# A graph attention kernel: queries spread two slots ahead, gathers held three steps back, and a block's later stages laid out over more slots

## The chip, the cores and the metric

The kernel runs on one core of a Trainium2 chip, as one program. The metric is the device time of one execution in microseconds (us). The kernel before took 2049.64 us as the median of 3 runs (2038.73, 2049.64 and 2051.2).

## The reference: what is computed

One layer of graph attention over 6250 nodes and 200000 edges, sorted by target node, with 8 heads of 16 columns, then a residual sum and a normalisation of each node's row:

```
q, k, v = x @ Wq + bq, x @ Wk + bk, x @ Wv + bv        # 6250 x 128 each
scores  = sum(q[dst] * k[src]) / 4 + edge_attr @ We + be   # per edge and head
e       = exp(scores - max of the scores of the edge's target)
probs   = e / (sum of e over the target's edges + 1e-10)
agg     = sum over a target's edges of probs * v[src]
out     = layernorm(x + agg @ Wo + bo)                 # 6250 x 128
```

## The kernel before, in words

**Tiling.** The edges are cut into 57 blocks (55 of 28 or 26 tiles of 128 edges, then one of 16 and one of 10). A block is two halves of at most 64 target nodes. A block is worked on in steps of 4 tiles, seven to a full block, so there are 392 steps. Before the loop, a table of k and v for all nodes is written to HBM.

**Slots.** Each engine runs one written-out loop over slots v = 0, 1, 2, ..., and a block has 7 slots. In slot v the engine issues the pieces of work that the helpers `step_in`, `chain` and `at_node` place there. `step_in(v)` is the step whose place is v; while blocks are full, step q has slot q. `chain(v, c)` is the block b with 7(b+1)+c = v, and `at_node(v, a)` is the block b with 7(b+2)+LAG+a = v. Nothing else orders the work: each engine goes through its own list in order, and semaphores hold an instruction, with all that is behind it in that engine's list, until what it needs is done.

**What each engine does in slot v** (kernel before, LAG = 5):

- GpSimd (POOL) has no slots. It issues the gathers, four to a step, one per tile: rows of the k and v table by source node (L493). From block 4 on (HELD) the first gather of step q waits until the sums of step q-15 are done, which PE does in slot q-2 (AHEAD = 2), and from block 2 on the second gather waits for a query spread.
- ScalarE (ACT): `gaps_to_nodes` of step v+3 (L566) and `hots_by_node` of step v+2 (L575) make the one-hot rows that spread a node's query to its edges; then, where their slot has come, the exponentials, copies of a block's rows, and `copy_weights` of step v-12 (L612).
- VectorE (DVE): `hots_by_edge` (L814) and `weigh` (L826) of step v-12, `multiply` of step v (L794: gathered k times spread q), the maxima over a block's edges and over blocks, `dot` of step v (L804), and the row work of older blocks up to `normalise` (L964), which is last in its slot.
- TensorE (PE): `spread_q` of step v (L1162), the edge terms, `sum_step` of step v-13 (L1197: weighted v added up by node), and a block's fold, left-over row and output rows.
- SyncE (SP) issues the plain DMAs, block by block, in one queue. `load_dst(b)` (L396, two DMAs of 448 KB for a full block) brings the target node of each edge, which `gaps_to_nodes` reads from the block's first step on. `store(b)` (L432) waits for `normalise(b)` at L429:

```
for b in range(NB + 3):              # SP, L436
    ...
    if b + 1 < NB:
        load_edges(b + 1)
    if b + XAHEAD < NB:
        load_x(b + XAHEAD)
    if b + 1 < NB:
        load_dst(b + 1)
        load_seq(b + 1)
    if b >= 3:
        store(b - 3)
```

The hold of the gathers, and ACT's wait for the loaded targets, in the kernel before:

```
if b >= HELD and t == t0:                                     # POOL
    pool.wait_ge(s_summed, q - AHEAD - SLOT - LAG)
if g == 0:                                                    # ACT, gaps_to_nodes
    act.wait_ge(s_dstbc[b % DBUF], 32 * (b // DBUF + 1))
```

Of the kernel before, what the change touches and what calls it, by code (L numbers as in the profile page):

```python
# [37 lines left out]
def graph_attention(nc, x_t, x_perm, x_rows, src, dst, src_blk, dst_blk, dst_chk, dst_ends, dst_row, dst_seq, edge_blk, edge_t,  # L38
# [9 lines left out]
    W, NH, SEQ = P // 2, 2 * len(TILES), 4 * P  # L48
    FIRST_TILE = [sum(TILES[:b]) for b in range(NB + 1)]
    SLOT = 7  # L50
    LAG = 5
    XAHEAD = 3

    HELD, AHEAD = 4, 2
    assert T <= SLOT * QUAD
    GS = [SLOT if t == T else -(-t // QUAD) for t in TILES]
    FIRST = [sum(GS[:b]) for b in range(NB + 1)]
# [4 lines left out]
    FIRST_PAIR = [sum(PADDED[:b]) for b in range(NB + 1)]  # L62
    NBUF, XBUF, DBUF, QBUF = 3, 7, 2, 3

    NHOT, NGAP, EHOT, WVBUF, SPREADS = 4, 3, 3, 3, 3
    EPAIRS = PADDED[0]
    SCALE = float(HD) ** -0.5
    KV, QKV = 2 * D, 3 * D
# [25 lines left out]
    with ctx:  # L94
# [221 lines left out]

        def spreads_ahead_of(q):

            return q - max(AHEAD, 15 - q // 2) + 1

        TABLE_DONE = [16 * len(range(i, len(GROUPS), STAGES)) for i in range(STAGES)]

# [19 lines left out]
        def step_in(v):  # L342

            b, g = divmod(v, SLOT)
            return FIRST[b] + g if 0 <= b < NB and g < GS[b] else None
# [11 lines left out]

            return FIRST[b] + sum(1 for t0, _ in STEP[b] if t0 < upto)

        SLOTS = range(SLOT * (NB + 2) + LAG + 9)  # L360

        def after(engine, name, semaphore, value):

# [108 lines left out]
        @block.gpsimd  # L472
        def _(pool):
            pool.memset(ident[:, :], 0.0).then_inc(s_setup, 1)
            pool.iota(iota_i[:, :], [[1, P]], base=0, channel_multiplier=0)
            pool.iota(part_i[:, :], [[0, 1]], base=0, channel_multiplier=1).then_inc(s_setup, 1)
            pool.wait_ge(s_setup, SETUP["ident zero"])
            pool.affine_select(out=ident[:, :], in_=ident[:, :], compare_op=ALU.not_equal, fill=1.0, base=0,
                               pattern=[[-1, P]], channel_multiplier=1).then_inc(s_setup, 1)
            def gather(b):  # L480
                for g, (t0, t1) in enumerate(STEP[b]):
                    q = FIRST[b] + g
                    if b == 1:
                        pool.wait_ge(s_pkv, len(HALVES) + min(8 * g, len(FIRST_HALVES)))
                    if NBUF <= b < HELD:
                        pool.wait_ge(s_weighted, steps_over(b - NBUF, t1))
                    for t in range(t0, t1):
                        column = FIRST_TILE[b] + t
                        if b >= HELD and t == t0:
                            pool.wait_ge(s_summed, q - AHEAD - SLOT - LAG)  # L490
                        if b >= 2 and t == t0 + 1:
                            pool.wait_ge(s_byedge, spreads_ahead_of(q))
                        pool.indirect_dma_start(  # L493
                            kv_buf[:, b % NBUF, t, :], None, kv_table,
                            bass.IndirectOffsetOnAxis(ap=src_i[:, column:column + 1], axis=0)
                            ).then_inc(s_kv[b % NBUF][g], 16)


            pool.wait_ge(s_srcfirst, 16)
            for g, (t0, t1) in enumerate(STEP[0]):  # L500
                if g >= 2:
                    pool.wait_ge(s_pkv, min(len(HALVES), 6 * g - 10))
                for t in range(t0, t1):
                    pool.indirect_dma_start(
                        x_first[:, t, :], None, x_rows, bass.IndirectOffsetOnAxis(ap=src_i[:, t:t + 1], axis=0)
                        ).then_inc(s_xfirst[g], 16)
            pool.wait_ge(s_src, 16)
            for i in range(STAGES):
                pool.wait_ge(s_table[i], TABLE_DONE[i])
            gather(1)  # L510
            pool.wait_ge(s_fartable, 16)
            general = is_general(pool)
            with pool.If(general == 0):
                for b in range(2, NB):
                    gather(b)
            with pool.Else():
                turn = pool.alloc_register("turn_pool")
                pool.reg_mov(turn, 0)
                with pool.Fori(0, NNB) as b:
                    with pool.Fori(0, NCH) as c:  # L520
                        r = pool.snap(turn, min_val=0, max_val=NNB * NCH)
                        after(pool, "pool", s_gload, r * 48 + 48)
                        pool.indirect_dma_start(
                            g_kv, None, kv_table, bass.IndirectOffsetOnAxis(ap=g_src, axis=0)).then_inc(s_ggather, 16)
                        pool.reg_add(turn, turn, 1)
# [3 lines left out]
        def _(act):  # L529
# [105 lines left out]
            with act.If(general == 0):  # L635
                for b in range(min(QBUF, NB)):
                    copy_q(b)
                act.wait_ge(s_node, NODE["of blocks"])
                for v in range(-3, SLOTS[-1]):
                    if step_in(v + 3) is not None:  # L640
                        gaps_to_nodes(step_in(v + 3))
                    if step_in(v + 2) is not None:
                        hots_by_node(step_in(v + 2))
                    if chain(v, 4) is not None:
                        exponentials(chain(v, 4))
                    if chain(v, 6) is not None and chain(v, 6) + QBUF < NB:
                        copy_q(chain(v, 6) + QBUF)
                    if at_node(v, 4) is not None:
                        copy_turned(at_node(v, 4))
                    if at_node(v, 5) is not None:  # L650
                        copy_projected(at_node(v, 5))
                    if step_in(v - SLOT - LAG) is not None:
                        copy_weights(step_in(v - SLOT - LAG))
                    if chain(v, -4) is not None:
                        copy_terms(chain(v, -4))
                    if at_node(v, 7) is not None:
                        inverse_deviation(at_node(v, 7))
            with act.Else():
                turn = act.alloc_register("turn_act")
                act.reg_mov(turn, 0)  # L660
# [21 lines left out]
        def _(dve):  # L682
# [285 lines left out]
            with dve.If(general == 0):  # L968
                for v in SLOTS:
                    if chain(v, -2) is not None:  # L970
                        runs_of_dst(chain(v, -2))
                    if step_in(v - SLOT - LAG) is not None:
                        hots_by_edge(step_in(v - SLOT - LAG))
                        weigh(step_in(v - SLOT - LAG))
                    if step_in(v) is not None:
                        multiply(step_in(v))
                    if at_node(v, 3) is not None and at_node(v, 3) + 1 < NB:
                        scale_carry(at_node(v, 3) + 1)
                    if chain(v, 0) is not None:
                        run_maxima(chain(v, 0))  # L980
                    if chain(v, 1) is not None:
                        crossing_maxima(chain(v, 1))
                    if chain(v, 3) is not None:
                        edge_maxima(chain(v, 3))
                    if step_in(v) is not None:
                        dot(step_in(v))
                    if at_node(v, 1) is not None:
                        copy_halves(at_node(v, 1))
                    if at_node(v, 2) is not None:
                        add_folded(at_node(v, 2))  # L990
                        divide(at_node(v, 2))
                    if at_node(v, 6) is not None:
                        moments_of_rows(at_node(v, 6))
                    if at_node(v, 8) is not None:
                        normalise(at_node(v, 8))
            with dve.Else():
                for g in range(GS[1]):
                    dve.wait_ge(s_kv[1][g], 16 * (STEP[1][g][1] - STEP[1][g][0]))
# [98 lines left out]
        def _(pe):  # L1097
# [52 lines left out]
            pe.wait_ge(s_const, CONST["scaled"])  # L1150
            pe.wait_ge(s_wrest, 112 + 32 * EGROUPS)

            def spread_q(v):
                q = step_in(v)
                b, g = STEPS[q]
                t0, t1 = STEP[b][g]
                pe.wait_ge(s_qcopied, b + 1)
# [97 lines left out]
            with pe.If(general == 0):  # L1255
                for b in range(min(QBUF, NB)):
                    project_q(b)
                for v in SLOTS:
                    if at_node(v, 3) is not None and at_node(v, 3) + 1 < NB:
                        leave_over(at_node(v, 3) + 1)  # L1260
                    if chain(v, 3) is not None:
                        turn_crossing(chain(v, 3))
                    if step_in(v) is not None:
                        spread_q(v)
                    if chain(v, -5) is not None:
                        for g in range(EGROUPS):
                            edge_terms(chain(v, -5), g)
# [5 lines left out]
                        sum_carry(at_node(v, 0))  # L1273
                    if chain(v, 1) is not None:
                        turn_ends(chain(v, 1))
                    if chain(v, 5) is not None and chain(v, 5) + QBUF < NB:
                        project_q(chain(v, 5) + QBUF)
                    if at_node(v, 2) is not None:
                        fold_halves(at_node(v, 2))
                    if at_node(v, 3) is not None:  # L1280
                        turn_aggregate(at_node(v, 3))
                    if at_node(v, 4) is not None:
                        finish_rows(at_node(v, 4))
            with pe.Else():
                turn = pe.alloc_register("turn_pe")
                pe.reg_mov(turn, 0)
# [105 lines left out]
```

## Time and profile before

| what | value |
|---|---|
| median of the runs | 2049.64 us |
| profiled execution: its own time, its span | 2046.62 us, 2044.5 us |
| busy: PE, DVE, ACT, POOL | 1363.9, 1492.8, 522.9, 1495.4 us |
| as shares of the span | 67%, 73%, 26%, 73% |
| chain that ended last, by engine | POOL 44%, issue 20%, PE 17%, DVE 11%, DMA 6%, ACT 2% |
| granted TensorE clock, mean over the span | 0.799 |

The busy shares count the time in which an engine ran an instruction. On POOL, each gather is one instruction. The chain is followed backwards from the last instruction, at each step to what released it; "issue" is time in which the engine waited for nothing that the profile shows. A granted clock of 1.0 is TensorE's higher level (2.4 GHz) and 0.5 its lower one (1.2 GHz).

### The profile page before, as it was taken

How to read it: one execution, taken by the hardware profiler on the slowest of the kernel's cores; microseconds unless marked ns; L12 is line 12 of the kernel's file. 1: busy time of each engine (PE TensorE's matmuls, PEld its weight loads, DVE VectorE, ACT ScalarE, POOL GpSimd, SP SyncE). 2: the span in 40 equal slices, each digit the busy share in tenths (PEclk: the TensorE clock that was granted, in tenths of full speed). 3: DMA queues.
4: the chain of work that ended last, by engine and by line, in shares of the span. 5: the costliest groups of instructions: out<-in, count | busy, mean ns of one | idle time of the engine just before them, and what ended most of it. 6: DMA issues, size and time to landing. Idle time of an engine off the chain costs nothing.

```text
span 2044.5 us, 23256 instructions
## 1 busy us (share of the span) xinstructions
PE 1363.9 (67%) x5480; PEld 936.8 (46%) x5480; DVE 1492.8 (73%) x3591; ACT 522.9 (26%) x1868; POOL 1495.4 (73%) x1572
## 2 busy tenths in 40 slices
PE   8676766665666757676665747667575757666766
PEld 6454544443444535454443535445354535444444
DVE  6787777676777767677777767677776777777775
ACT  1432323222232312223232322323132222323221
POOL 6777777777777777777777777777777777777760
PEclk9787778787787878788787878877787887878776
DMA  8856565565656556565656556565655556565540
GB/s 320 244 145 187 148 177 156 168 163 145 184 147 181 152 165 166 148 185 144 188 147 177 152 157 174 141 189 147 175 157 171 164 154 179 146 187 146 167 116 7
DMA packets 123027, 335.73 MB, mean 164 GB/s; under 512 B 47359, under 2 KB 55300, under 8 KB 115852
## 3 DMA queue, kind: packets, MB, share of 16 engines
q0 software_dynamic: 74624, 203.26, 34.8%
q1 hardware_dynamic: 45520, 124.28, 22.0%
q10 hardware_dynamic: 2748, 6.69, 0.9%
q8 instruction: 47, 0.77, 0.2%
q14 instruction: 88, 0.72, 0.1%
HBM read 323.82 MB, written 10.29 MB: 163 GB/s over the span
## 4 chain that ended last, share of the span: by engine, by line
POOL 44%; issue 20%; PE 17%; DVE 11%; DMA 6%; ACT 2%; ACTq 0%; DVEq 0%
POOL kv_buf L493 44%; PE ps_a L1197 6%; DMA kv_buf<-kv_table,src_i 5%; PE ps_q L1162 4%; PE ps_t L1162 2%; DVE wv L826 2%; DVE prod L794 1%; PE ps_s L1235 1%; PE ps_a L1205 1%; DVE x_first L814 1%; PE ps_e L1174 1%; DVE score L804 1%; DVE run_max L913 1%; DVE cand L910 1%; DVE run_fwd L916 1%
## 5 line engine op out<-in xcount | busy, mean ns | idle before, releaser
L493 POOL DMA_INDIRECT kv_buf<-kv_table,src_i x1536 | 1467.9, 956 | 486.8 <-issue 436.2
L1197 PE MATMUL ps_a<-wv,x_first 128*128 128x272 f32 x1564 | 527.2, 468 | 153.7 <-ACT wv L612 125.3
L1197 PEld LDWEIGHTS ps_a<-wv,x_first 128*128 128x128 f32 x1564 | 344.2, 229 | 303.3 <-ACT wv L612 143.1
L794 DVE TENSOR_TENSOR prod<-ps_q,kv_buf 128x512 f32<-128x512 f32 x262 | 180.2, 688 | 317.8 <-issue 255.7
L1162 PE MATMUL ps_q<-q_blk,x_first 128*128 128x256 f32 x1046 | 346.1, 463 | 2.5 <-ACT x_first L575 2.0
L804 DVE TENSOR_REDUCE score<-prod 128x32 f32<-128x512 f32 (+1 forms) x392 | 267.1, 681 | 7.9 <-issue 0.2
L826 DVE TENSOR_TENSOR wv<-kv_buf,ps_w 128x512 f32<-128x512 f32 (+1 forms) x392 | 266.0, 678 | 1.6 <-ACT keep L604 0.2
L1162 PEld LDWEIGHTS ps_q<-q_blk,x_first 128*128 128x128 f32 x1046 | 227.4, 231 | 56.6 <-issue 20.3
L1240 PE MATMUL ps_a<-sums_sb,carry_from 128*1 128x136 f32 x112 | 34.1, 407 | 324.6 <-DVE sums_sb L938 324.6
L620 ACT COPY agg_t<-ps_a 128x128 f32<-128x128 f32 x57 | 15.2, 266 | 863.3 <-PE ps_a L1246 863.3
L794 DVE TENSOR_TENSOR prod<-ps_t,kv_buf 128x512 f32<-128x512 f32 (+1 forms) x130 | 89.3, 687 | 154.4 <-issue 131.2
L566 ACT ACTIVATE x_first<-dst_bc,neg_node 128x256 f32<-128x256 int32 (+1 forms) x392 | 196.9, 502 | 3.7 <-DMA dst_bc<-in_dst_row 3.7
L1162 PE MATMUL ps_t<-q_blk,x_first 128*128 128x256 f32 x518 | 169.7, 459 | 0.1
L1240 PEld LDWEIGHTS ps_a<-sums_sb,carry_from 128*1 128x1 f32 x112 | 4.8, 81 | 345.9 <-DVE sums_sb L938 345.9
L814 DVE TENSOR_TENSOR x_first<-iota_n,rel 128x256 f32<-128x256 f32 (+1 forms) x392 | 162.6, 415 | 0.0
L575 ACT ACTIVATE x_first<-x_first 128x256 f32<-128x256 f32 (+1 forms) x392 | 157.9, 403 | 15.8 <-PE ps_q L1162 12.4
L1162 PEld LDWEIGHTS ps_t<-q_blk,x_first 128*128 128x128 f32 x518 | 111.5, 229 | 25.9 <-issue 8.7
L1210 PE MATMUL ps_a<-sums_sb,carry_from 64*1 64x136 f32 x114 | 26.5, 319 | 125.4 <-DVE sums_sb L933 125.2
L612 ACT COPY wv<-weight 128x32 f32<-128x32 f32 (+1 forms) x392 | 94.0, 240 | 45.9 <-PE ps_a L1197 44.5
L602 ACT ACTIVATE ps_w<-run_fwd 128x112 f32<-128x112 f32 (+3 forms) x114 | 29.4, 258 | 286.5 <-issue 272.6
L886 DVE TENSOR_TENSOR_SCAN ps_s<-seq_far,seq_left,ps_s 8x512 f32<-8x512 f32 x57 | 72.3, 1269 | 5.0 <-PE ps_s L1219 5.0
L1210 PEld LDWEIGHTS ps_a<-sums_sb,carry_from 64*1 64x1 f32 x114 | 4.6, 77 | 150.4 <-DVE sums_sb L933 148.0
(140 smaller groups left out, 1512.6 us busy)
## 6 DMA issues: line engine op xcount, KB each, us to landing
edge_f<-in_edge_blk SPq DMA_DIRECT2D x55, 1024.0 KB, 6.3
dst_bc<-in_dst_row SPq DMA_DIRECT2D x108, 448.0 KB
kv_buf<-kv_table,src_i POOLq DMA_INDIRECT x1536, 2.8
kv_table<-kv_buf ACTq DMA_DIRECT2D x12, 512.0 KB, 8.4
xt_blk<-in_x_t SPq DMA_DIRECT2D x114, 32.0 KB, 4.8
out<-y_out SPq DMA_DIRECT2D x114, 32.0 KB, 2.1
kv_buf<-in_x_perm SPq DMA_DIRECT2D x5, 512.0 KB, 6.8
edge_f<-in_edge_blk SPq DMA_DIRECT2D x2, 512.0 KB, 5.5
```

The lines of the kernel that those rows point to most:

```text
L493: pool.indirect_dma_start(kv_buf[:, b % NBUF, t, :], None, kv_table, bass.IndirectOffsetOnAxis(ap=src_i[:, column:column + 1], axis=0)).th ...
L566: act.activation(gaps[:, q % NGAP, 0:(t1 - t0) * W], dst_bc[:, b % DBUF, t0 * W:t1 * W], ACT.Abs, bias=neg_node[:, b:b + 1]).then_inc(s_ga ...
L575: act.activation(near_hots[:, q % NHOT, 0:(t1 - t0) * W], gaps[:, q % NGAP, 0:(t1 - t0) * W], ACT.Relu, bias=1.0, scale=-1.0).then_inc(s_n ...
L612: act.copy(wv[:, q % WVBUF, 0:t1 - t0, D:WV], by_head(weight[:, b % 2, :], TILES[b])[:, :, t0:t1].rearrange("p h t -> p t h")).then_inc(s_ ...
L794: dve.tensor_tensor(prod[:, q % 2, 0:n * D].rearrange("p (t d) -> p t d", d=D), ps_q[q % SPREADS][:, 0:n * D].rearrange("p (t d) -> p t d" ...
L804: dve.tensor_reduce(score[:, b % 2, :, t0:t1].rearrange("p h t -> p t h"), prod[:, q % 2, 0:(t1 - t0) * D].rearrange("p (t h d) -> p t h d ...
L814: dve.tensor_tensor(edge_hots[:, q % EHOT, 0:pairs * P].rearrange("p (k j n) -> p k j n", j=2, n=W), iota_n[:, 0:W].rearrange("p (a b n) - ...
L826: dve.tensor_tensor(wv[:, q % WVBUF, 0:t1 - t0, 0:D].rearrange("p t (h d) -> p t h d", d=HD), kv_buf[:, b % NBUF, t0:t1, D:KV].rearrange(" ...
L886: dve.tensor_tensor_scan(turned_ends, far[:, 0:SEQ], turned_ends, left, ALU.add, ALU.max).then_inc(s_seqf, 1)
L1162: one = pe.matmul(ps_q[q % SPREADS][:, k * 2 * D:(k + 1) * 2 * D], near_hots[:, q % NHOT, k * P:(k + 1) * P], q_blk[:, b % QBUF, :], start ...
L1197: one = pe.matmul(sums(b), edge_hots[:, q % EHOT, k * P:(k + 1) * P], wv[:, q % WVBUF, 2 * k:2 * k + 2, :].rearrange("p j w -> p (j w)"), ...
L1240: pe.matmul(left_over(b), carry_from[:, 2 * b:2 * b + 1], sums_sb[:, (b - 1) % 2, :], start=True, stop=True).then_inc(s_left, 1)
```

## The change

It changes the places of work in the slots, the condition of two waits, and the number of one buffer:

- LAG goes from 5 to 6 and AHEAD from 2 to 3, so a held gather of step q waits for the sums of step q-17, which PE now does in slot q-3. `weigh`, `hots_by_edge` and `copy_weights` of slot v are now those of step v-13, and `sum_step` those of step v-14.
- From block 4 on, a gather no longer waits for a query spread; blocks 2 and 3 still do.
- PE spreads the query of step v+2 in slot v, and so ACT makes the gaps of step v+5 and the one-hot rows of step v+4 there. The one-hot rows get 8 buffers instead of 4.
- A block's later stages move. In slots after 7b, for block b: crossing maxima 8 to 9, edge maxima 10 to 11, exponentials 11 to 12, fold's sum and division 21 to 23, turned aggregate 22 to 25, output rows (`finish_rows`) 23 to 26, moments 25 to 28, inverse deviation 26 to 29, `normalise` 27 to 30. The left-over row of the next block goes from 22 to 24, its scaling to 25.
- SP's list is not touched.

```diff
-    LAG = 5
+    LAG = 6
-    HELD, AHEAD = 4, 2
+    HELD, AHEAD, SPREAD_AHEAD = 4, 3, 2
-    NHOT, NGAP, EHOT, WVBUF, SPREADS = 4, 3, 3, 3, 3
+    NHOT, NGAP, EHOT, WVBUF, SPREADS = 8, 3, 3, 3, 3
-            return q - max(AHEAD, 15 - q // 2) + 1
+            return q - max(AHEAD, 15 - q // 2) + SPREAD_AHEAD
...
-                        if b >= 2 and t == t0 + 1:
+                        if 2 <= b < HELD and t == t0 + 1:
                             pool.wait_ge(s_byedge, spreads_ahead_of(q))
...
-                for v in range(-3, SLOTS[-1]):
-                    if step_in(v + 3) is not None:
-                        gaps_to_nodes(step_in(v + 3))
-                    if step_in(v + 2) is not None:
-                        hots_by_node(step_in(v + 2))
+                for v in range(-3 - SPREAD_AHEAD, SLOTS[-1]):
+                    if step_in(v + 3 + SPREAD_AHEAD) is not None:
+                        gaps_to_nodes(step_in(v + 3 + SPREAD_AHEAD))
+                    if step_in(v + 2 + SPREAD_AHEAD) is not None:
+                        hots_by_node(step_in(v + 2 + SPREAD_AHEAD))
...
-                    if chain(v, 1) is not None:
-                        crossing_maxima(chain(v, 1))
+                    if chain(v, 2) is not None:
+                        crossing_maxima(chain(v, 2))
...
-                    if at_node(v, 8) is not None:
-                        normalise(at_node(v, 8))
+                    if at_node(v, 10) is not None:
+                        normalise(at_node(v, 10))
...
-                for v in SLOTS:
-                    if at_node(v, 3) is not None and at_node(v, 3) + 1 < NB:
-                        leave_over(at_node(v, 3) + 1)
+                for v in range(-SPREAD_AHEAD, SLOTS[-1] + 1):
+                    if at_node(v, 4) is not None and at_node(v, 4) + 1 < NB:
+                        leave_over(at_node(v, 4) + 1)
...
-                    if step_in(v) is not None:
-                        spread_q(v)
+                    if step_in(v + SPREAD_AHEAD) is not None:
+                        spread_q(step_in(v + SPREAD_AHEAD))
```

## Rows read from the trace of the kernel before

**Rows 1.** The page's costliest groups: the gathers.
```profile
L493 POOL DMA_INDIRECT kv_buf<-kv_table,src_i x1536 | 1467.9, 956 | 486.8 <-issue 436.2
```

**Rows 2.** Waits of POOL: us in total, times, longest us.
```profile
POOL kv_buf L493 <- issue: 436.2, 1432, 0.3
POOL kv_buf L493 <- PE ps_a L1197: 32.1, 66, 2.4
```

**Rows 3.** Timeline of POOL: start, duration, count, idle time before it and its releaser.
```profile
1308.25 0.94 POOL L493 DMA_INDIRECT kv_buf<-kv_table,src_i  x1 [2.41 <-PE ps_a L1197]
...
1989.00 0.94 POOL L493 DMA_INDIRECT kv_buf<-kv_table,src_i  x1 [3.72 <-PE ps_t L1162]
```

**Rows 4.** Waits of SP's DMA queue: us in total, times, longest us.
```profile
SPq L429 <- DVE y_out L964: 1112.5, 57, 21.7
```

**Rows 5.** Timeline of SP's queue, one block.
```profile
1005.75 2.55 SPq L432 DMA_DIRECT2D out<-y_out  x2
1008.34 0.59 SPq L416 DMA_DIRECT2D edge_f<-in_edge_blk  x1
...
1011.12 1.16 SPq L396 DMA_DIRECT2D dst_bc<-in_dst_row  x2
```

**Rows 6.** DMA issues by line: count, KB each, median us from issue to landing.
```profile
kv_buf<-kv_table,src_i POOLq DMA_INDIRECT x1536, 2.8
...
out<-y_out SPq DMA_DIRECT2D x114, 32.0 KB, 2.1
```

**Rows 7.** Timeline of all engines over the same block.
```profile
1004.45 0.38 DVE L964 TENSOR_SCALAR y_out<-y_in,moments,rstd 128x128 f32<-128x128 f32 x1
...
1010.72 0.30 DVE L938 TENSOR_TENSOR sums_sb<-ps_a,sums_sb 1x136 f32<-1x136 f32 x1
...
1011.49 0.29 DVE L950 TENSOR_TENSOR agg_n<-sums_sb,rec 128x128 f32<-128x128 f32 x1
...
1013.48 2.02 PE L1197 MATMUL ps_a<-wv,x_first 128*128 128x272 f32 x4
...
1015.96 0.69 DVE L794 TENSOR_TENSOR prod<-ps_t,kv_buf 128x512 f32<-128x512 f32 x1 [3.14 <-issue]
...
1017.71 0.51 ACT L566 ACTIVATE x_first<-dst_bc,neg_node 128x256 f32<-128x256 int32 x1
1018.12 0.40 ACT L575 ACTIVATE x_first<-x_first 128x256 f32<-128x256 f32 x1
...
1019.58 0.67 DVE L804 TENSOR_REDUCE score<-prod 128x32 f32<-128x512 f32 x1
...
1021.64 0.25 ACT L612 COPY wv<-weight 128x32 f32<-128x32 f32 x1
...
1024.72 1.08 PE L1197 MATMUL ps_a<-wv,x_first 128*128 128x272 f32 x4
...
1030.75 0.49 ACT L566 ACTIVATE x_first<-dst_bc,neg_node 128x256 f32<-128x256 int32 x1
```

**Rows 8.** Stretches: busy us of PE, PEld, DVE, ACT, POOL, granted clock, DMA share, GB/s.
```profile
1008.00:1024.00 16.00, 12.23 (x51) 7.91 (x52) 11.64 (x28) 2.83 (x9) 12.04 (x14) 0.74 0.88 234
1024.00:1040.00 16.00, 12.57 (x45) 9.08 (x43) 12.87 (x34) 6.42 (x24) 12.04 (x14) 0.79 0.36 103
240.00:740.00 500.00, 326.14 (x1323) 221.54 (x1323) 364.86 (x872) 128.77 (x465) 373.89 (x394) 0.80 0.58 163
1992.00:2045.00 53.00, 35.96 (x127) 22.27 (x126) 31.50 (x96) 7.44 (x37) 0.44 (x1) 0.66 0.04 11
...
1006.00:1016.00 10.00, 4.93 (x14) 3.13 (x14) 5.18 (x15) 0.00 (x0) 7.56 (x9) 0.50 0.81 234
```

**Rows 9.** Timeline near the start: a target load's issue and its reader on ACT.
```profile
72.26 1.12 SPq L396 DMA_DIRECT2D dst_bc<-in_dst_row  x2
...
85.09 0.51 ACT L566 ACTIVATE x_first<-dst_bc,neg_node 128x256 f32<-128x256 int32 x1 [1.20 <-DMA dst_bc<-in_dst_row]
```

**Rows 10.** The edge features' load (L416): its landing over all 57.
```profile
DMA to landing us min/median/max: 4.9/6.3/9.7
```

More of the change, by code:

```diff
@@ L358, in steps_over @@
             return FIRST[b] + sum(1 for t0, _ in STEP[b] if t0 < upto)
-        SLOTS = range(SLOT * (NB + 2) + LAG + 9)
+        SLOTS = range(SLOT * (NB + 2) + LAG + 11)
         def after(engine, name, semaphore, value):
@@ L638, in _ @@
                 act.wait_ge(s_node, NODE["of blocks"])
-                for v in range(-3, SLOTS[-1]):
-                    if step_in(v + 3) is not None:
-                        gaps_to_nodes(step_in(v + 3))
-                    if step_in(v + 2) is not None:
-                        hots_by_node(step_in(v + 2))
[L644 to L651, printed above, removed]
+                for v in range(-3 - SPREAD_AHEAD, SLOTS[-1]):
[3 more added lines that the diff above has]
+                        hots_by_node(step_in(v + 2 + SPREAD_AHEAD))
+                    if chain(v, 5) is not None:
+                        exponentials(chain(v, 5))
+                    if chain(v, 7) is not None and chain(v, 7) + QBUF < NB:
+                        copy_q(chain(v, 7) + QBUF)
+                    if at_node(v, 6) is not None:
+                        copy_turned(at_node(v, 6))
+                    if at_node(v, 7) is not None:
+                        copy_projected(at_node(v, 7))
                     if step_in(v - SLOT - LAG) is not None:
@@ L655, in _ @@
                         copy_terms(chain(v, -4))
-                    if at_node(v, 7) is not None:
-                        inverse_deviation(at_node(v, 7))
+                    if at_node(v, 9) is not None:
+                        inverse_deviation(at_node(v, 9))
             with act.Else():
@@ L976, in _ @@
                         multiply(step_in(v))
-                    if at_node(v, 3) is not None and at_node(v, 3) + 1 < NB:
-                        scale_carry(at_node(v, 3) + 1)
+                    if at_node(v, 5) is not None and at_node(v, 5) + 1 < NB:
+                        scale_carry(at_node(v, 5) + 1)
                     if chain(v, 0) is not None:
                         run_maxima(chain(v, 0))
-                    if chain(v, 1) is not None:
-                        crossing_maxima(chain(v, 1))
-                    if chain(v, 3) is not None:
-                        edge_maxima(chain(v, 3))
+                    if chain(v, 2) is not None:
+                        crossing_maxima(chain(v, 2))
+                    if chain(v, 4) is not None:
+                        edge_maxima(chain(v, 4))
                     if step_in(v) is not None:
@@ L988, in _ @@
                         copy_halves(at_node(v, 1))
[L989 to L993, printed above, removed]
+                    if at_node(v, 3) is not None:
+                        add_folded(at_node(v, 3))
+                        divide(at_node(v, 3))
                     if at_node(v, 8) is not None:
-                        normalise(at_node(v, 8))
+                        moments_of_rows(at_node(v, 8))
+                    if at_node(v, 10) is not None:
+                        normalise(at_node(v, 10))
             with dve.Else():
@@ L1151, in _, with spread_q @@
             pe.wait_ge(s_wrest, 112 + 32 * EGROUPS)
-            def spread_q(v):
-                q = step_in(v)
+            def spread_q(q):
                 b, g = STEPS[q]
@@ L1257, in _ @@
                     project_q(b)
-                for v in SLOTS:
-                    if at_node(v, 3) is not None and at_node(v, 3) + 1 < NB:
-                        leave_over(at_node(v, 3) + 1)
+                for v in range(-SPREAD_AHEAD, SLOTS[-1] + 1):
+                    if at_node(v, 4) is not None and at_node(v, 4) + 1 < NB:
+                        leave_over(at_node(v, 4) + 1)
                     if chain(v, 3) is not None:
                         turn_crossing(chain(v, 3))
-                    if step_in(v) is not None:
-                        spread_q(v)
+                    if step_in(v + SPREAD_AHEAD) is not None:
+                        spread_q(step_in(v + SPREAD_AHEAD))
                     if chain(v, -5) is not None:
@@ L1275, in _ @@
                         turn_ends(chain(v, 1))
-                    if chain(v, 5) is not None and chain(v, 5) + QBUF < NB:
-                        project_q(chain(v, 5) + QBUF)
+                    if chain(v, 6) is not None and chain(v, 6) + QBUF < NB:
+                        project_q(chain(v, 6) + QBUF)
                     if at_node(v, 2) is not None:
                         fold_halves(at_node(v, 2))
[L1280 to L1283, printed above, removed]
+                    if at_node(v, 5) is not None:
+                        turn_aggregate(at_node(v, 5))
+                    if at_node(v, 6) is not None:
+                        finish_rows(at_node(v, 6))
             with pe.Else():
```

## The prediction

> **What bounds the kernel now.** I began with the costliest groups: the gathers keep POOL busy for 1467.9 us and idle for 486.8 us before them, 436.2 us of it with nothing to wait for [rows 1]. The waits of POOL say what that is: 1432 gaps of 0.305 us, one between any two gathers [rows 2]. So a gather takes 0.956 + 0.305 = 1.26 us, the 28 of a block 35.3 us, and the 1536 about 1936 us of the 2044.5. POOL is as good as full, and its real stalls are small: 66 waits for the sums, 32.1 us less 66 x 0.305 = 12.0 us [rows 2], the last of them over 0.3 us at 1308 us, and one of 3.72 - 0.30 = 3.4 us for a query spread near the end [rows 3]. That is 15.4 us, and all that looser waits of POOL can win.
>
> Next I asked which queue the moved stages pass through. The waits of SP show that it spends 1112.5 us, 19.5 us a block, at L429 in front of the output rows of `normalise` [rows 4]. The timeline of SP shows what is queued behind: store, edge features, x, and `dst_bc`, the targets of a later block [rows 5]. By the loop, `load_dst(B)` comes right behind `store(B-5)`. This is the part of the profile that decides.
>
> **The change, part by part.**
>
> *Looser waits of POOL.* One more step back for the sums and no wait for the spreads: -15.4 us at best, if nothing takes their place.
>
> *Queries two slots ahead.* No instruction is added. PE's spread in slot v now needs `multiply` of v-1 (three banks), a wait with the sums of slot v behind it, for which the gather of step v+3 waits. That loop is 5.0 us of gathers, 2.8 landing [rows 6], 0.7 for `multiply`, 2.0 each for spread and sums at the low clock [rows 7]: 12.5 us, against 20.2 us for the four steps it spans. Hidden, cost 0; its cover is POOL's pace.
>
> *The tail.* The last output row moves from slot 419 to 422. After the last gather 53 us are left [rows 8] for some 30 slots, 1.8 us each: +5 us, bounded by 0 (empty slots are free) and twice that.
>
> *Where the target load meets its reader.* `load_dst(B)` waits behind `normalise(B-5)`. Before, that is slot 7B-8, and ACT reads the targets (first gaps of block B) in slot 7B-3: five slots, some 25 us. In the trace `normalise` ends at 1004.83, the load is issued at 1011.12, and ACT's first gaps of that block start at 1030.75 [rows 5, 7]. After, `normalise` comes three slots later (one by LAG, two by the layout) and the gaps two earlier, so both stand in slot Z = 7B-5, and there `normalise` is the last thing DVE does, the gaps the first thing ACT does. So ACT stops at the head of slot Z until DVE has ended it, SP has stored and issued, and the load has landed. Behind the gaps, in ACT's list, is `copy_weights` of slot Z; for it waits PE's sum of slot Z; for that waits the gather of step Z+3. This closes a loop through POOL, once a block:
>
> 1. From N, the end of `normalise`: SP issues edge features at +3.5 us and targets at +6.3 us (1008.34 and 1011.12 less 1004.83) [rows 5, 7].
> 2. Landing. Where the trace shows ACT waiting for such a load, it starts 12.8 us after the issue [rows 9], with the gathers running beside it. The DMA share is 0.88 in the 16 us that hold these loads and 0.36 in the 16 us after [rows 8], so the loads are (0.88 - 0.36) x 16 = 8.3 us of all 16 engines. In the stopped loop POOL has run dry by then (point 5), so I take 8.3 us from the edge issue plus the 2.1 us that a small transfer takes [rows 6]: N + 13.9. Bounds: 12.8 us from the issue, N + 19.1; and the quickest of the 57 loads of edge features (a larger load), 4.9 us [rows 10], N + 11.2.
> 3. ACT makes gaps, one-hot rows and weights: 0.51 + 0.40 + 0.25, overlapping a little, 1.1 us; PE's sum took 2.02 us at 1013.48 and 1.08 us at 1024.72 [rows 7]. After PE's stop around 1006 the granted clock was 0.50, the 1.2 GHz level, up to 1016 [rows 8], so I take 2.0. With 0.1 for the hand-over the sum is done at S = N + 17.1 (13.5 to 22.3).
> 4. POOL then issues steps Z+3 to Z+7. The 20th gather starts 19 x 1.26 = 23.9 us later and lands at S + 26.7 [rows 1, 6]. DVE is there in time: a whole block of its work is 365/500 of 35.3 = 26 us, and it has five of seven slots to do [rows 8]. PE has 326/500 of 35.3 = 23 us to a block, in the same way.
> 5. Slot Z+7 on DVE: from `multiply` to the end of `dot`, the scans over blocks between them, 1020.25 - 1015.96 = 4.3 us; then fold and division, which move into this slot, 1.06; `normalise` 0.38 [rows 7]. The next N is S + 32.4. POOL, after seven steps, runs dry at S + 35.3.
>
> The loop takes 17.1 + 32.4 = 49.5 us a block, 14.2 more than POOL's 35.3. It holds for the targets of blocks 5 to 56, 52 times: +738 us (551 to 1009). The 15.4 us vanish too, but what POOL then waits for is this sum.
>
> TensorE: Matmul & The Clock Gate of the Trainium skill (Part 1: The HAM clock gate) says that the default state is throttled and that activity releases it, a rule against a change that makes PE stop. The low clock after the stop around 1006 agrees [rows 8]; with 1.08 us for the sum instead of 2.0 the total would be some 48 us lower.
>
> **Sum**, on the profiled execution's own 2046.6 us: -15 + 5 + 738 = **2775 us**. That execution is 3 us under the median of the runs shown, less than the terms are known to.
>
> **Rivals.**
>
> *The load lands as the quickest one did* (N + 11.2, sum at the high clock): 45.9 us a block, +551, 2588 us. For it: nothing else is in flight. Against: two transfers of 448 KB behind one of 1024 KB. The Trainium skill, in DMA: Bandwidth & Descriptors (Anatomy of one DMA), fits GpSimd-path transfers by 2.0 us plus bytes over 436 GB/s; for 896 KB that is an estimated 4.1 us from the issue, and by it the whole kernel would come to about 2590 us with the slow sum. The 12.8 us in the trace speak against it as long as other traffic runs; no run yet shows the load alone.
>
> *The load lands as slowly as shown at the start* (N + 19.1): 54.7 us a block, 3045 us. For it: 12.8 us is measured. Against: then the gathers ran beside it.
>
> *Not slower.* If ACT's stop never reaches POOL, POOL stays the bound, its stalls go, and the time is 2046.6 - 15.4 + 5 = 2036 us. The place that decides is the gather of step Z+3: the loop is covered if N to S takes at most 35.3 - 32.4 = 2.9 us. For it: POOL was ahead of all others before, and ACT is busy for 129 of 500 us only [rows 8]. Against: SP alone needs 6.3 us to get to the issue.
>
> *The spreads don't get ahead*, since PE waits for DVE's `multiply`: the time would again be near 2036 us plus what PE loses, but the target load stands in the same slot as its reader all the same; so it has no chance of its own.
>
> **Chances.** Forecast 74% (2650 to 2900 on its own), quick landing 10%, slow landing 10%, not slower 4%, anything else 2%. The range 2570 to 3045 us takes in the forecast and both bounds of the landing. A change of about 1% is what a measurement of this kernel can tell from none. Faster by over 1% would be under 2026 us, 10 us below what all of POOL's stalls can give: 2%. Within 1%: 4%. Slower: 94%.
>
> **What would show it.** In the profile of the changed kernel ACT waits at L566 for the DMA of `dst_bc`, some 15 us or more, once in each block from the fifth on; POOL waits about 14 us a block for the sums of L1197, all else on its chain as before; stores stand some 49 us apart on SP; POOL's busy time is unchanged, its share near 54%. The landing of the targets is 7 to 8 us after their issue. I am wrong if ACT never waits for `dst_bc`, if POOL's waits stay at some 30 us in all, or if POOL waits for something else than the sum of slot Z.

## The result and the profile after

The changed kernel takes 2619.94 us (median of 10 runs, 2614.34 to 2624.58), the kernel before in the same comparison 2046.79 us: a ratio of 1.2803, 95% interval 1.2782 to 1.2823. It is 28% slower. The forecast was 2775 us, range 2570 to 3045.

The page of the changed kernel, its chain and two of its groups; the columns are those of [rows 1].

```profile
DMA 25%; POOL 23%; issue 17%; PE 14%; DVE 12%; SPq 8%; ACT 1%; ACTq 0%; DVEq 0%
...
L493 POOL DMA_INDIRECT kv_buf<-kv_table,src_i x1536 | 1466.2, 955 | 1060.6 <-PE ps_a L1196 611.1
...
L566 ACT ACTIVATE x_first<-dst_bc,neg_node 128x256 f32<-128x256 int32 (+1 forms) x392 | 197.8, 505 | 1390.8 <-DMA dst_bc<-in_dst_row 1390.8
```

POOL's work is what it was [rows 1], 1466.2 us against 1467.9. Its idle time is 574 us longer, and the wait for the sums 579 us. DMA and SP's queue, hardly on the chain before, now hold a third of it. The waits of the changed kernel (us in total, times, longest) name both ends of the new chain, and those of SP's queue what stands between:

```profile
ACT x_first L566 <- DMA dst_bc<-in_dst_row: 1390.8, 55, 27.6
...
POOL kv_buf L493 <- PE ps_a L1196: 611.1, 69, 12.7
```

```profile
SPq L429 <- DVE y_out L964: 2014.6, 57, 39.0
```

In the kernel before, ACT hardly waited for the targets:

```profile
ACT x_first L566 <- DMA dst_bc<-in_dst_row: 3.7, 3, 2.1
```

Against [rows 2] POOL waits 611 us for the sums instead of 32; against [rows 4] SP stands in front of `normalise` for 2015 us instead of 1113. One turn of the loop, from the timeline of the changed kernel:

```profile
1031.99 1.01 POOL L493 DMA_INDIRECT kv_buf<-kv_table,src_i  x1 [11.92 <-PE ps_a L1196]
...
1053.72 0.69 DVE L794 TENSOR_TENSOR prod<-ps_q,kv_buf 128x512 f32<-128x512 f32 x1 [2.44 <-issue]
...
1058.76 0.34 DVE L964 TENSOR_SCALAR y_out<-y_in,moments,rstd 128x128 f32<-128x128 f32 x1
...
1060.00 3.33 SPq L432 DMA_DIRECT2D out<-y_out  x2
...
1063.37 0.58 SPq L416 DMA_DIRECT2D edge_f<-in_edge_blk  x1
...
1066.16 1.17 SPq L396 DMA_DIRECT2D dst_bc<-in_dst_row  x2
...
1075.42 0.51 ACT L566 ACTIVATE x_first<-dst_bc,neg_node 128x256 f32<-128x256 int32 x1 [26.84 <-DMA dst_bc<-in_dst_row]
...
1076.42 2.18 PE L1196 MATMUL ps_a<-wv,x_first 128*128 128x272 f32 x4 [15.07 <-ACT wv L612]
...
1078.87 1.01 POOL L493 DMA_INDIRECT kv_buf<-kv_table,src_i  x1 [11.90 <-PE ps_a L1196]
```

Read it from the top. POOL is released at 1031.99; the sixteenth gather from there has landed when DVE multiplies at 1053.72. `normalise` ends at 1059.10 (N), SP stores and issues, ACT gets its targets at 1075.42, PE its weights at 1076.42, and POOL goes on at 1078.87: 46.9 us for a block that took 35.3. The same turn as the forecast had it, in us:

| | forecast | measured |
|---|---|---|
| N to the issue of the edge features / of the targets | 3.5 / 6.3 | 4.3 / 7.1 |
| N to ACT's start on the targets | 13.9 | 16.3 |
| N to the released gather (S) | 17.1 | 19.8 |
| S to the next N | 32.4 | 27.1 |
| period | 49.5 | 46.9 |

### The profile page after: what moved, and what is told of

It is laid out like the page before. It is cut to its first block, busy times and chain, and to the rows that moved or that the text cites. A ratio compares the mean times of both kernels' runs of the same rounds, so it can differ in the third digit from the quotient of the medians.

```text
span 2619.1 us, 23252 instructions
## 1 busy us (share of the span) xinstructions
PE 1369.1 (52%) x5480; PEld 910.6 (35%) x5480; DVE 1492.8 (57%) x3591; ACT 529.8 (20%) x1868; POOL 1493.8 (57%) x1572
## 3 DMA queue, kind: packets, MB, share of 16 engines
q0 software_dynamic: 74624, 203.26, 27.1%
q1 hardware_dynamic: 45520, 124.28, 17.5%
## 4 chain that ended last, share of the span: by engine, by line
DMA 25%; POOL 23%; issue 17%; PE 14%; DVE 12%; SPq 8%; ACT 1%; ACTq 0%; DVEq 0%
POOL kv_buf L493 23%; DMA dst_bc<-in_dst_row 17%; PE ps_a L1196 7%; DMA out<-y_out 5%; DMA kv_buf<-kv_table,src_i 3%; DVE ps_s L886 3%; PE ps_q L1161 2%; DVE seq_b L892 2%; SPq L386 2%; PE ps_t L1161 2%; SPq L387 2%; SPq L432 1%; DVE score L804 1%; SPq L429 1%; SPq L416 1%
## 5 line engine op out<-in xcount | busy, mean ns | idle before, releaser
L493 POOL DMA_INDIRECT kv_buf<-kv_table,src_i x1536 | 1466.2, 955 | 1060.6 <-PE ps_a L1196 611.1
L1196 PE MATMUL ps_a<-wv,x_first 128*128 128x272 f32 x1564 | 533.4, 473 | 775.0 <-ACT wv L612 774.3
L1161 PE MATMUL ps_q<-q_blk,x_first 128*128 128x256 f32 x1046 | 352.0, 470 | 128.0 <-DVE prod L794 124.0
L1161 PE MATMUL ps_t<-q_blk,x_first 128*128 128x256 f32 x518 | 178.5, 478 | 66.4 <-DVE prod L794 65.7
L1173 PE MATMUL ps_e<-edge_f,w_e 128*32 128x512 f32 (+1 forms) x456 | 87.3, 852 | 0.0
L630 ACT ACTIVATE rstd<-moments,eps_c 128x1 f32<-128x1 f32 x57 | 16.8, 294 | 280.0 <-DVE moments L958 280.0
L892 DVE TENSOR_TENSOR_SCAN seq_b<-seq_far,ps_s 8x512 f32<-8x512 f32 x57 | 68.3, 1198 | 0.0
L583 ACT ACTIVATE terms_t<-ps_e,be_col 128x512 f32<-128x512 f32 (+1 forms) x57 | 38.7, 679 | 12.7 <-PE ps_e L1173 11.3
```

Of the source, the lines that this page charges most:

```text
L493: pool.indirect_dma_start(kv_buf[:, b % NBUF, t, :], None, kv_table, bass.IndirectOffsetOnAxis(ap=src_i[:, column:column + 1], axis=0)).th ...
L892: dve.tensor_tensor_scan(seq_b[:, ::-1], far[:, 1:SEQ + 1][:, ::-1], turned_ends[:, ::-1], FAR, ALU.add, ALU.max).then_inc(s_seqb, 1)
L1161: one = pe.matmul(ps_q[q % SPREADS][:, k * 2 * D:(k + 1) * 2 * D], near_hots[:, q % NHOT, k * P:(k + 1) * P], q_blk[:, b % QBUF, :], start ...
L1196: one = pe.matmul(sums(b), edge_hots[:, q % EHOT, k * P:(k + 1) * P], wv[:, q % WVBUF, 2 * k:2 * k + 2, :].rearrange("p j w -> p (j w)"), ...
```

## The experiments

**The target load ahead of the store.** In SP's list of the changed kernel:

```diff
+                    if b == 0:
+                        load_dst(1)
                     if b + 1 < NB:
-                        load_dst(b + 1)
                         load_seq(b + 1)
+                    if b + 2 < NB:
+                        load_dst(b + 2)
                     if b >= 3:
                         store(b - 3)
```

> The changed kernel, with one thing moved in SP's list: the load of the targets of block b+2 stands ahead of the store of block b-3 instead of behind it. Theory (the target load queued behind the store closes the loop): ACT never waits for the targets, POOL is full again at 1.26 us a gather with none of its 12 to 15 us of stalls, period 35.3 us a block, 2035 us (2025 to 2050). Rival 1 (three steps back is too tight a hold, or the longer layout itself slows the loop): 2500 us or more, POOL still waiting some 11 us a block for the sums. Rival 2 (spreads two ahead make PE wait for DVE, some 190 us in all): 2200 us or more.

It took 2038.01 us, ratio 0.9958 (0.9942 to 0.9975). Waits of POOL, and then of ACT, in this run:

```profile
POOL kv_buf L496 <- issue: 460.9, 1513, 0.3
...
POOL kv_buf L496 <- PE ps_a L1199: 6.4, 21, 0.3
```

```profile
ACT x_first L569 <- DMA dst_bc<-in_dst_row: 6.8, 2, 4.8
```

All of the 28% is gone with the load of the targets moved ahead of one store. 21 waits of POOL for the sums at 0.3 us are the ordinary gaps, so none of its stalls is left, and ACT waits for targets twice, at the start. That shows the cause: the load's place behind the store, and neither the hold, the layout nor the spreads by themselves.

**How far back the hold reaches.** Three runs change how many steps back the changed kernel's gathers are held for the sums. Two and four are set by AHEAD, which also shifts a little what the gathers of blocks 2 and 3 wait for; six stands in POOL's wait itself and spares the last two blocks. The edits for two and for six:

```diff
-    HELD, AHEAD, SPREAD_AHEAD = 4, 3, 2
+    HELD, AHEAD, SPREAD_AHEAD = 4, 2, 2
```

```diff
-                            pool.wait_ge(s_summed, q - AHEAD - SLOT - LAG)
+                            pool.wait_ge(s_summed, q - (6 if b < NB - 2 else AHEAD) - SLOT - LAG)
```

> The changed kernel with gathers held two steps back, as before the change. Theory: one step of 5.0 us more in the loop, 51.9 us a block, or 50.5 if the load lands sooner beside fewer gathers: 2805 to 2880 us; so the third step back saves some 240 us here, and the change without it would have been slower still. Rival (the looser hold does harm): 2560 us or less.

> The changed kernel with gathers held four steps back instead of three. Theory (the blocked sum is that of slot Z+1, one later than forecast, and four steps of gathers lie between it and the next normalise): one step of 5.0 us leaves the loop, 46.9 to 41.9 us a block, or 43 if the load then lands later beside more gathers: 2360 to 2420 us. Rival (POOL's stall is a fixed cost, or the load alone sets the period): 2620 us, no step.

> The changed kernel with the gathers held for the sums six steps back instead of three, but for the last two blocks. Theory: POOL isn't reached by the stop any more, but DVE is, since its one-hot rows wait for the same blocked sum; from that sum to the next normalise are then 20 to 21 us of DVE work instead of 27.1, and 19.8 to 22 us back: 40 to 43 us a block, 2350 us (2290 to 2440). Rival (the hold is what makes the kernel slow; POOL alone bounds it): 2036 us.

They took 2758.1 us (1.3455, 1.3409 to 1.35), 2415.43 us (1.1784, 1.1737 to 1.1831) and 2223.75 us (1.0853, 1.0827 to 1.0878): four steps in its range, two and six below theirs. Timelines of two, four and six steps, one turn each:

```profile
1028.46 1.01 POOL L493 DMA_INDIRECT kv_buf<-kv_table,src_i  x1 [14.86 <-PE ps_a L1196]
...
1060.16 0.34 DVE L964 TENSOR_SCALAR y_out<-y_in,moments,rstd 128x128 f32<-128x128 f32 x1
...
1067.41 1.17 SPq L396 DMA_DIRECT2D dst_bc<-in_dst_row  x2
...
1074.40 0.51 ACT L566 ACTIVATE x_first<-dst_bc,neg_node 128x256 f32<-128x256 int32 x1 [24.45 <-DMA dst_bc<-in_dst_row]
...
1077.86 1.01 POOL L493 DMA_INDIRECT kv_buf<-kv_table,src_i  x1 [14.65 <-PE ps_a L1196]
```

```profile
1045.08 1.01 POOL L493 DMA_INDIRECT kv_buf<-kv_table,src_i  x1 [8.01 <-PE ps_a L1196]
...
1066.88 0.34 DVE L964 TENSOR_SCALAR y_out<-y_in,moments,rstd 128x128 f32<-128x128 f32 x1
...
1074.20 1.16 SPq L396 DMA_DIRECT2D dst_bc<-in_dst_row  x2
...
1084.35 0.51 ACT L566 ACTIVATE x_first<-dst_bc,neg_node 128x256 f32<-128x256 int32 x1 [27.79 <-DMA dst_bc<-in_dst_row]
...
1087.81 1.01 POOL L493 DMA_INDIRECT kv_buf<-kv_table,src_i  x1 [7.78 <-PE ps_a L1196]
```

```profile
1009.97 1.01 POOL L493 DMA_INDIRECT kv_buf<-kv_table,src_i  x1 [5.25 <-PE ps_a L1196]
...
1027.88 0.34 DVE L964 TENSOR_SCALAR y_out<-y_in,moments,rstd 128x128 f32<-128x128 f32 x1
...
1035.23 1.16 SPq L396 DMA_DIRECT2D dst_bc<-in_dst_row  x2
...
1046.53 0.51 ACT L566 ACTIVATE x_first<-dst_bc,neg_node 128x256 f32<-128x256 int32 x1 [26.11 <-DMA dst_bc<-in_dst_row]
...
1049.99 1.01 POOL L493 DMA_INDIRECT kv_buf<-kv_table,src_i  x1 [5.23 <-PE ps_a L1196]
```

From these and the turn above:

| steps back | S to N | N to S | period | targets' issue to ACT's start |
|---|---|---|---|---|
| 2 | 32.0 | 17.4 | 49.4 | 7.0 |
| 3 (the change) | 27.1 | 19.8 | 46.9 | 9.3 |
| 4 | 22.1 | 20.6 | 42.7 | 10.2 |
| 6 | 18.3 | 21.8 | 40.0 | 11.3 |

S to N falls by some 5.0 us, four gathers, with each step up to four, until at six DVE's own work is what is left: it is busy for 17.5 of the 18 us from 1010 to 1028. DVE is stopped by the same blocked sum, which its one-hot rows wait for, so the loop can close without POOL; in the run with six steps:

```profile
DVE x_first L814 <- PE ps_a L1196: 645.2, 102, 13.7
```

What is won in S to N is partly given back from two steps to four: the more gathers run on beside the load, the later it lands. That give-back is why the step from two to three saves 138 us and not the 240 that I expected. At six, the turn shown is one of the slowest: over the whole run the median from one released gather to the next is 38.8 us, below the 40 to 43 that I expected, and POOL's waits for the sums are 219.6 us, 4.2 a block. Over all turns of each run the median from the targets' issue to ACT's start is 6.8, 9.0, 10.1 and 9.6 us with two, three, four and six steps, so the give-back ends at four.

**The targets first, but still behind the store.** In SP's list of the changed kernel:

```diff
                     if b + 1 < NB:
+                        load_dst(b + 1)
                         load_edges(b + 1)
                     if b + XAHEAD < NB:
                         load_x(b + XAHEAD)
                     if b + 1 < NB:
-                        load_dst(b + 1)
                         load_seq(b + 1)
```

> The changed kernel with the targets' load still behind the store, but ahead of the edge features and of x. Theory: its issue comes 2.8 us earlier and it doesn't land behind 1 MB of edge features; from normalise to its landing some 12 us instead of 16.3, so the loop is 4 to 5 us shorter: 42 to 43 us a block, 2400 us (2340 to 2480). Rival (the wait for the targets is not what closes the loop): 2620 us as before the move.

It took 2423.24 us (1.1847, 1.1821 to 1.1872), inside the range. ACT still waits for the targets once a block:

```profile
ACT x_first L566 <- DMA dst_bc<-in_dst_row: 1186.1, 53, 24.3
```

In its two turns between 1028 and 1084 us the targets are issued 3.9 and 4.2 us after N instead of 7.1, and ACT starts 7.9 us after the issue in the median of the run instead of 9.0. So the earlier issue and the quicker landing, with no megabyte ahead, make up 197 us of the 573, the issue the larger part; the rest stays as long as the load stands behind the store.

**Two slots between normalise and the reader, in two ways.** First the spreads back in their own slot:

```diff
-    HELD, AHEAD, SPREAD_AHEAD = 4, 3, 2
+    HELD, AHEAD, SPREAD_AHEAD = 4, 3, 0
...
-            return q - max(AHEAD, 15 - q // 2) + SPREAD_AHEAD
+            return q - max(AHEAD, 15 - q // 2) + 1
```

> The changed kernel with the queries spread in their own slot again, all else as changed. The targets' reader then stands two slots behind normalise. Theory: the stop stays but the loop holds two steps of gathers instead of four, so from the blocked sum to the next normalise are 7 x 1.26 + 2.8 + 5.4 = 17.0 us instead of 27.1; with 19.8 us from normalise to that sum 36.8 us a block, with 22.1 us (gathers beside the load all the way) 39.1: 2115 to 2235 us, 2180 the middle. Rival 1 (the longer layout and the hold cost by themselves): 2500 us or more. Rival 2 (the spreads alone cost): 2036 us, no wait for the targets.

It took 2319.37 us (1.1336, 1.1312 to 1.136), 84 us above its range, and POOL's wait for the sums fell to 309 us. DVE's waits in this run:

```profile
DVE wv L826 <- ACT keep L604: 326.1, 54, 8.2
DVE prod L794 <- PE ps_q L1161: 277.0, 146, 11.1
DVE prod L794 <- PE ps_t L1161: 138.4, 72, 4.6
```

DVE waits 415 us for spreads, which in the changed kernel take 79 us of it (57.2 and 21.4). With no spread in hand, DVE must first wait until PE has worked off what stood behind the blocked sum. I had left that path out. The chain of this run, a few links of one turn, goes through PE's spreads, sums and query projection to DVE and not through POOL:

```profile
1005.80 1.71 PE ps_q L1161 x4
1007.50 1.81 PE ps_a L1196 x4
...
1010.49 0.72 PE ps_s L1234 x2
1011.22 1.72 PE ps_q L1161 x4
...
1015.53 0.69 DVE score L804
```

The 326 us for the exponentials (L604), which stand behind the stop in ACT's list, are not on it: in this turn that wait is over at 1003.23, and the one for a spread only at 1007.54. Then the same two slots by the other way: the spreads stay ahead, and the fold, left-over row and output rows go back to their old distances:

```diff
-                    if at_node(v, 10) is not None:
-                        normalise(at_node(v, 10))
+                    if at_node(v, 8) is not None:
+                        normalise(at_node(v, 8))
...
```

> The changed kernel with the fold, the left-over row and the output rows back at their old distances (the scan, the spreads and the hold stay as changed), so normalise comes two slots ahead of the targets' reader, as where the spreads were put back in place, which took 2319 us. Theory, with what that run taught (its DVE had no spread in hand while PE stood still, and waited 415 us for spreads): here DVE has two in hand, and the loop is that of the gathers, 16 us to the next normalise and 20 to 22.5 back: 36 to 38.7 us a block, 2070 to 2215 us, DVE's waits for spreads under 120 us. Rival (only the distance from normalise to the reader counts): 2320 us again.

It took 2096.27 us (1.0225, 1.0199 to 1.025), inside the range; stores stand 36.8 us apart (1003.67 and 1040.46). DVE's waits for spreads are 160 us, more than I expected and far under 415:

```profile
DVE prod L794 <- PE ps_q L1161: 104.5, 46, 11.1
DVE prod L794 <- PE ps_t L1161: 55.3, 26, 3.1
```

So not only the distance counts: two spreads in hand, which brought the reader to the wrong place, also soften the stop, as far as DVE's waits tell; the two runs differ in the place of the rows as well, so how much is due to which is not shown.

**The spreads alone, on the kernel before.** The same shift of ACT's and PE's lists as in the change, with LAG, the hold and the layout of before:

```diff
-    HELD, AHEAD = 4, 2
+    HELD, AHEAD, SPREAD_AHEAD = 4, 2, 2
-    NHOT, NGAP, EHOT, WVBUF, SPREADS = 4, 3, 3, 3, 3
+    NHOT, NGAP, EHOT, WVBUF, SPREADS = 8, 3, 3, 3, 3
...
```

> The kernel before with only the queries spread two slots ahead (and 8 buffers of one-hot rows). normalise stands three slots ahead of the targets' reader there instead of five. Theory: the loop is near break-even: from the blocked sum two steps of gathers to the next normalise, 7 x 1.26 + 2.8 + 2.3 = 13.9 us, and 17.7 to 22.5 us back to the sum, 31.6 to 36.4 us a block against 35.3, so 2040 to 2105 us; up to 2150 if ACT's exponentials, also behind the stop, come late. ACT waits for the targets once a block. Rival (spreads ahead cost by themselves, since PE waits for DVE): 2150 us or more without that wait. Rival (they are free, and three slots are enough): 2047 us and no such wait.

It took 2114.74 us (1.0333, 1.0295 to 1.0372), between the main range and its upper bound. Three slots are not enough either:

```profile
ACT x_first L566 <- DMA dst_bc<-in_dst_row: 1005.6, 54, 22.0
...
POOL kv_buf L493 <- PE ps_a L1196: 113.0, 85, 4.4
```

**The move without the change.** The kernel before, with the target load ahead of the store, by the first diff of this section:

> The kernel before, with the targets' load of block b+2 put ahead of the store of block b-3, and nothing else. Theory (there the load had five slots to spare): no change, 2047 us, ratio 0.998 to 1.002; so what the reordered changed kernel wins comes from the looser waits of POOL. Rival (the order of the loads is worth something by itself, by spreading the traffic): 2038 us, the same as the reordered changed kernel.

It took 2039.57 us, ratio 0.996 (0.9946 to 0.9975): the rival is right and I was wrong; the order is worth 0.4%, 8.4 us, by itself. That is as much as the changed kernel with the load moved wins (8.5 us), so that gain can't be put down to the looser waits of POOL. In the profile the last gather ends at 1988.9 instead of 1992.4 us, POOL having 3 real stalls for sums in the main part instead of 11. Why fewer, the runs don't tell.

**The load moved, the rows back.** Both edits on the changed kernel:

> The changed kernel with the targets' load ahead of the store, and the fold, left-over row and output rows back at their old distances. Theory (POOL is full and nothing else counts until the last gather): 2036 us, 0 to 4 us under the run with the load moved alone, by two slots fewer at the end. Rival (the wider layout is what keeps DVE and PE from waiting for each other): 2045 us or more, POOL's waits for the sums back at 12 us.

It took 2034.49 us (2031.72 to 2035.99), ratio 0.9936 (0.9922 to 0.9951). It beats both kernels, and also the reordered kernel before, whose runs, measured beside it, lie at 2037.33 to 2041.91. What is left of the change there (LAG, the spreads ahead, the looser hold and the places of the maxima and exponentials) is worth some 5 us once its load is out of the way; which of them gives it is not shown.

## Why the prediction was right, and where its size was off

- *POOL is as good as full, looser waits win 15.4 us at best.* As a bound it holds: with the load moved no stall is left, and the last gather ends at 1982.4 us, or at 1977.9 with the rows back, instead of 1992.4. The kernel gains 8.5 us in the one and 13.4 in the other. But the order of the loads alone gives 8.4 on the kernel before, so at most some 5 us, in the second of the two, are left for the looser waits.
- *The tail, +5 us.* With the load moved 53.7 us are left after the last gather (2036.1 less 1982.4), against 52.1 before: 1.6 us more.
- *The load and its reader meet in slot Z; the loop runs through SP, the load, ACT, PE's sum and POOL.* Right, but for the one step of the next point: every link has its row in the turn above, and moving the load alone removes the loss.
- *For `copy_weights` of slot Z waits PE's sum of slot Z; for that the gather of step Z+3.* This step failed, by one slot. ACT copies in slot v the weights of step v-13, and PE sums in slot v those of step v-14. So the blocked sum is that of slot Z+1 and the held gather that of step Z+4. Point 4's S + 26.7 for the last landing was 21.7 (1053.72 less 1031.99), one step of 5.0 us too many. What the prediction named as a sign of being wrong, that POOL waits for another sum than that of slot Z, came true in this way.
- *By then POOL has run dry, landing N + 13.9.* The size was off, for the most part for the same reason. With one step more in hand POOL issues until 1066.97, N + 7.9 instead of N + 2.9, and the targets reach ACT 9.3 us after their issue instead of 7.6. Another 0.8 us is the store, which takes 3.33 us of SP's list here and took 2.55 in [rows 5]. The errors partly cancel: -5.3 and +2.7 us a block. The first alone, 52 x 5.3 = 276 us off the 2775, would have left the range, so that the result lies in it is partly luck. The run held two steps back has the loop that I described, released at step Z+3, and there it measures 32.0 + 17.4 = 49.4 us against 32.4 + 17.1, with 7.0 us for the landing: both halves were right in sum, the place in the list was not.
- *52 blocks.* ACT waits for targets 55 times, against 3 in the kernel before. The loss over the kernel with the load moved, 2619.1 less 2036.1 us of span, is 11.2 us for each of 52, a little under the 11.6 of the turn shown.
- *PE's sum at the lower clock.* Right: it took 2.18 us. PE stands still from 1062 to 1076, and the granted clock is 0.50 there and while the sum runs, the 1.2 GHz level; it is 1.00 in the stretch from 1081 to 1089. It had fallen before this stop already: it was 1.00 from 1040 to 1046 and 0.50 from 1059 to 1062, after PE had waited 3.55 us for DVE up to 1058.13. Columns as in [rows 8], changed kernel:

```profile
1062.00:1076.00 14.00, 0.00 (x0) 0.00 (x0) 4.88 (x18) 0.58 (x2) 3.92 (x4) 0.50 0.73 196
1076.00:1079.00 3.00, 2.58 (x6) 2.01 (x7) 0.36 (x2) 2.97 (x10) 0.13 (x1) 0.50 0.00 0
1081.00:1089.00 8.00, 8.00 (x42) 6.33 (x41) 3.33 (x6) 3.33 (x12) 5.87 (x8) 1.00 0.36 103
```

- *Rivals.* Not slower: fell, POOL was reached. Quick landing: 4.9 us after the issue was not seen for a full block; in the changed kernel it took 7.9 to 10.1 us, and with POOL dry, held two steps back, 6.2 to 7.6. The Trainium skill's fit for GpSimd-path transfers (DMA: Bandwidth & Descriptors, Anatomy of one DMA), by which I estimated 4.1 us, is not borne out for these loads from SP's queue, neither behind a megabyte of another nor ahead of it (7.9 us in the median). Slow landing: 12.8 us was not seen in the loop of the changed kernel either; 10.1 is the most there, and 11.5 with the hold at four steps.

## What to carry to other kernels

Before a stage is moved to another slot, list what each queue holds behind it: a store that waits for the stage also holds every load that stands later in that queue. Count a load's slack in slots from what it is queued behind to its first reader, and add up the shifts of both ends; here three later and two earlier used up exactly the five there were. Where engines run at different lags, write down for each which step it handles in the slot, since one slot is one whole step in the loop.

## What the runs showed of the hardware that was not expected

The landing of the same 896 KB comes later with more gathers beside it: 6.8 us after the issue in the median with the hold at two steps (POOL dry soon), 9.0 at three and 10.1 at four; at six it is 9.6, no later. And the order of SP's plain loads alone was worth 0.4% on a kernel in which no engine waited long for them (0.9946 to 0.9975).
